# Transposing softmax weights on VectorE with a DMA exchange in a self-attention kernel

## The diff under test

p is no longer transposed by TensorE. GpSimd writes it in two halves of 32 columns (`p_norm[:, :, j]`), and VectorE transposes its 32 x 32 blocks twice, into `p_off` and into `p_t`; for the blocks off the diagonal four DMAs overwrite half of `p_t` with blocks of `p_off` from the other 32 partitions. The result of the attention now lies, for tiles of odd `e`, in the other half of the partitions, so v is used where it is, and x Wr of odd tiles is brought to the other half by two DMAs (`swap_r`) in place of GpSimd's four copies of v (`swap_v`). The store becomes four DMAs. The attention's matmuls are done in two passes, between those of the scores, and scores and attention get tiles of their own in PSUM in place of `parts`.

```diff
-        v_swapped = sb("v_swapped", [P, R, C, 2, D])
+        ev = sb("ev", [P, R, C, 5, 2, D])
...
+        p_off = sb("p_off", [P, 2, 2, S, C * T])
+        p_t = sb("p_t", [P, 2, 2, S, C * T])
...
+        s_ps = ps("s_ps", [P, C, 2 * T, M])
+        att_ps = ps("att_ps", [P, 2, C, 2 * D])
...
+            def swap_r(n, r):
+                sp.wait_ge(prod_copied, n * 2 * C + 2 * C)
+                for o in range(2):
+                    sp.dma_start(ev[o * M:(o + 1) * M, r, :, 4].rearrange("p c h d -> p c (h d)"),
+                                 ev[(1 - o) * M:(2 - o) * M, r, :, 2].rearrange("p c h d -> p c (h d)"))\
+                      .then_inc(r_moved[r], 16)
+            def swap_p(n, r):
+                sp.wait_ge(p_turned, n * 2 + 2)
+                for b in range(2):
+                    for j in range(2):
+                        of, to = b * M + (1 - j) * S, b * M + j * S
+                        sp.dma_start(p_t[to:to + S, r % 2, 1 - j].rearrange("p i g -> p (i g)"),
+                                     p_off[of:of + S, r % 2, j].rearrange("p i g -> p (i g)"))\
+                          .then_inc(p_moved[r], 16)
             def store(n, r):
                 sp.wait_ge(y_ready, n * C + C)
-                sp.dma_start(out_chunks[n], y_out[:, r].rearrange("p c h e d -> p (c h e) d"))\
-                  .then_inc(y_stored[r], 16)
+                for e, of, to in ((0, 0, 0), (0, 1, 1), (1, 0, 1), (1, 1, 0)):
+                    sp.dma_start(out_chunks[n][to * M:(to + 1) * M, e::2],
+                                 y_out[of * M:(of + 1) * M, r, :, :, e].rearrange("p c h d -> p (c h) d"))\
+                      .then_inc(y_stored[r], 16)
             def step(n, k, r):
+                if past(n, 1) and exists(n - 1):
+                    swap_r(n - 1, (r - 1) % R)
+                    swap_p(n - 1, (r - 1) % R)
                 if exists(n + 3) and exists(n + 3 + R):
                     reload(n + 3 + R, (r + 3) % R)
...
             def await_attend(n, k, r):
-                pe.wait_ge(pt_copied, n + 1)
-                pe.wait_ge(v_moved, n * 4 + 4)
+                pe.wait_ge(p_moved[r], k * 64 + 64)
...
+            def attend(n, r, second):
+                if second:
+                    pe.wait_ge(att_begun, n * 4 + 4)
+                    pe.sem_inc(att_resumed, 1)
                 for c in range(C):
+                    for e in range(2):
+                        for b in range(2):
+                            h, o, half = b ^ second, b ^ e, slice(b * M, (b + 1) * M)
+                            last = pe.matmul(att_ps[o * M:(o + 1) * M, h, c, e * D:(e + 1) * D],
+                                             p_t[half, r % 2, :, :, c * T + 2 * h + e].rearrange("p j i -> p (j i)"), ev[half, r, c, 1 + 2 * e, h],
+                                             start=True, stop=True)
...
-            def transpose_p(n, r):
-                pe.wait_ge(p_ready, n + 1)
-                for c in range(C):
-                    for h in range(2):
-                        last = pe.transpose(pt_ps[c][:, h], p_norm[:, r % 2, c, 2 * h:2 * h + 2].rearrange("p a b -> p (a b)"),
-                                            ident[:])
-                last.then_inc(pt_ready, 1)
...
+                for second in range(2):
+                    if scored:
+                        score(n + 1, (r + 1) % R, second)
+                    if attended:
+                        attend(n - 2, (r - 2) % R, second)
...
-            def copy_pt(n, r):
-                dve.wait_ge(pt_ready, n + 1)
...
-                dve.tensor_copy(p_t[:, r % 2].rearrange("p c h m -> p c (h m)"), parts[:, 2:4, 0]).then_inc(pt_copied, 1)
+            def transpose_p(n, k, r):
+                dve.wait_ge(p_ready, n + 1)
...
+                for turned in (p_off, p_t):
+                    dve.transpose(turned[:, r % 2].rearrange("p j i g -> p j g i"),
+                                  p_norm[:, r % 2].rearrange("p j c t i -> p j (c t) i")).then_inc(p_turned, 1)
+            def add_residual(n, k, r, c):
+                dve.wait_ge(att_ready, n * 4 + 4)
+                if c == 0:
+                    dve.wait_ge(r_moved[r], k * 32 + 32)
...
                 if exists(n - 3):
-                    add_residual(n - 3, (r - 3) % R, 0)
-                if exists(n - 2):
-                    copy_pt(n - 2, (r - 2) % R)
-                if exists(n - 3):
-                    add_residual(n - 3, (r - 3) % R, 1)
+                    add_residual(*at(n, k, r, -3), 0)
+                    add_residual(*at(n, k, r, -3), 1)
+                if past(n, 1) and exists(n - 1):
+                    transpose_p(*at(n, k, r, -1))
...
-                        pool.tensor_copy(v_swapped[e * M:(e + 1) * M, r, c], ev[(1 - e) * M:(2 - e) * M, r, c, 1, e])\
-                            .then_inc(v_moved, 1)
```

More of the change, by code:

```diff
@@ L70, in recommender_self_attention @@
         t_sb = sb("t_sb", [P, 2, C, N])
-        ev = sb("ev", [P, R, C, 2, 2, 2, D])
-        v_swapped = sb("v_swapped", [P, R, C, 2, D])
+        ev = sb("ev", [P, R, C, 5, 2, D])
         shifted = sb("shifted", [P, 2, C, T, M])
@@ L77, in recommender_self_attention @@
         row_inv = sb("row_inv", [P, 2, C, T, 1])
-        p_norm = sb("p_norm", [P, 2, C, T, M])
-        p_t = sb("p_t", [P, 2, C, 2, P])
+        p_norm = sb("p_norm", [P, 2, 2, C, T, S])
+        p_off = sb("p_off", [P, 2, 2, S, C * T])
+        p_t = sb("p_t", [P, 2, 2, S, C * T])
         y_pre = sb("y_pre", [P, 2, C, 2, 2 * D])
@@ L105, in recommender_self_attention @@
         x_loaded = [sem(f"x_loaded_{s}") for s in range(R)]
-        v_awaited = sem("v_awaited")
-        v_moved = sem("v_moved")
+        p_moved = [sem(f"p_moved_{s}") for s in range(R)]
+        r_moved = [sem(f"r_moved_{s}") for s in range(R)]
         y_stored = [sem(f"y_stored_{s}") for s in range(R)]
@@ L125, in recommender_self_attention @@
         p_ready = sem("p_ready")
-        pt_ready = sem("pt_ready")
-        pt_copied = sem("pt_copied")
+        p_turned = sem("p_turned")
         att_begun = sem("att_begun")
+        att_resumed = sem("att_resumed")
         att_ready = sem("att_ready")
@@ L191, in _ @@
             for s in range(R):
-                sp.wait_ge(y_stored[s], 16 * len(range(s, PAIRS, R)))
+                sp.wait_ge(y_stored[s], 64 * len(range(s, PAIRS, R)))
         @block.tensor
@@ L198, in keep_warm @@
                 for _ in range(n):
-                    pe.matmul(att_ps[0][0][:, 0:P], warm[:], warm[:], start=True, stop=True)
+                    pe.matmul(att_ps[:, 0, 0, 0:P], warm[:], warm[:], start=True, stop=True)
             pe.wait_ge(warm_ready, 1)
@@ L205, in _ @@
             for n in range(2):
-                last = pe.transpose(parts[:, 2, 0, n * D:(n + 1) * D], w_in[:, n, :], ident[:])
+                last = pe.transpose(t_ps[:, 1, n * D:(n + 1) * D], w_in[:, n, :], ident[:])
             last.then_inc(w_t_ready, 1)
@@ L243, in await_score, with score @@
                     pe.wait_ge(shift_ready, n)
-            def score(n, r, second, attended):
+            def score(n, r, second):
                 if second:
                     pe.wait_ge(s_begun, n * 4 + 4)
-                    if attended:
-                        pe.wait_ge(att_begun, n * 4 - 8)
                     pe.sem_inc(s_resumed, 1)
@@ L256, in score @@
                         d, rows = slice(a * M, (a + 1) * M), slice(t * P + b * M, t * P + (b + 1) * M)
-                        last = pe.matmul(s_ps[c][b * M:(b + 1) * M, t], xt[d, r, c, rows], t_sb[d, r % 2, c, rows],
+                        last = pe.matmul(s_ps[b * M:(b + 1) * M, c, t], xt[d, r, c, rows], t_sb[d, r % 2, c, rows],
                                          start=not second and t == 0, stop=bool(second), skip_group_check=True)
@@ L262, in await_attend @@
             def await_attend(n, k, r):
-                pe.wait_ge(pt_copied, n + 1)
-                pe.wait_ge(v_moved, n * 4 + 4)
+                pe.wait_ge(p_moved[r], k * 64 + 64)
                 if past(n, 1):
                     pe.wait_ge(y_added, n * C)
-            def attend(r, scored):
+            def attend(n, r, second):
+                if second:
+                    pe.wait_ge(att_begun, n * 4 + 4)
+                    pe.sem_inc(att_resumed, 1)
                 for c in range(C):
-                    for h in range(2):
[L271 to L278, removed]
@@ L280, in transpose_p @@
-            def transpose_p(n, r):
-                pe.wait_ge(p_ready, n + 1)
-                for c in range(C):
-                    for h in range(2):
-                        last = pe.transpose(pt_ps[c][:, h], p_norm[:, r % 2, c, 2 * h:2 * h + 2].rearrange("p a b -> p (a b)"),
-                                            ident[:])
-                last.then_inc(pt_ready, 1)
+                    for e in range(2):
[4 more added lines that the diff above has]
+                                             start=True, stop=True)
```

(46 more changed lines are left out.)

## The computation

```python
q, k, v, r = (jnp.einsum('bmd,de->bme', x, W) for W in (Wq, Wk, Wv, Wr))
scores = jnp.einsum('bme,bne->bmn', q, k)
alphas = jax.nn.softmax(scores, axis=2)
new_e = jnp.einsum('bmn,bne->bme', alphas, v)
return jax.nn.relu(r + new_e)
```

## Where the time went without the edit

| what | before |
|---|---|
| time, median of 3 runs | 901.04 us (900.51 to 902.23) |
| the profiled execution: time, span | 901.68 us, 899.9 us |
| granted TensorE clock, mean | 0.998 |
| busy TensorE / VectorE / ScalarE / GpSimd | 886.2 / 675.4 / 732.4 / 678.7 us |
| DMA queue q1, share of 16 engines | 71.3% |
| longest wait of VectorE: row_max for the scores | 188.0 us in 128 waits |
| longest wait of ScalarE: t_sb for t | 149.7 us in 128 waits |

### Its profile

How to read it: one execution, slowest core, us unless ns; L and a number is a source line. 1 busy time by engine, 2 the same in 40 slices (tenths; PEclk the granted TensorE clock), 3 DMA queues, 4 the chain that set the end, 5 groups by cost and what they waited for, 6 DMA issues and landing times.

```text
span 899.9 us, 45682 instructions
## 1 busy us (share of the span) xinstructions
PE 886.2 (98%) x16664; PEld 820.2 (91%) x16664; DVE 675.4 (75%) x1155; ACT 732.4 (81%) x1413; POOL 678.7 (75%) x1030
## 2 busy tenths in 40 slices
PE   8999999999999999999999999999999999999995
PEld 7999999999999999999999999999999999999994
DVE  5677777777777777777777777777777777777774
ACT  6888888887888888788878888887888888788874
POOL 4887777777777777777777777777777777777772
PEclk9999999999999999999999999999999999999999
DMA  9877777767776776777677677767776776777533
GB/s 157 142 156 167 148 147 153 166 140 155 158 153 143 156 167 140 151 155 160 142 155 163 147 147 155 164 140 153 157 156 145 157 163 141 150 158 157 120 94 120
DMA packets 666271, 134.95 MB, mean 150 GB/s; under 512 B 534656, under 2 KB 666240, under 8 KB 666240
## 3 DMA queue, kind: packets, MB, share of 16 engines
q1 hardware_dynamic: 664752, 134.19, 71.3%
q10 hardware_dynamic: 1488, 0.33, 0.2%
HBM read 67.37 MB, written 67.11 MB: 149 GB/s over the span
## 4 chain that ended last, share of the span: by engine, by line
PE 98%; ACT 1%; DVE 0%; POOL 0%; ACTq 0%; issue 0%; DVEq 0%
PE parts L257 16%; PE prod L232 14%; PE prod L237 13%; PE prod L233 13%; PE parts L274 12%; PE parts L285 8%; PE t_ps L219 7%; PE t_ps L221 7%; PE t_ps L220 7%; DVE y_pre L447 0%; POOL xt_lo L493 0%; ACT y_out L363 0%; PE parts L199 0%; ACT L330 0%; ACTq L325 0%
## 5 line engine op out<-in xcount | busy, mean ns | idle before, releaser
L493 POOL TENSOR_TENSOR xt_lo<-xt,xt_hi 128x512 fp32r<-128x512 f32 x255 | 323.8, 1292 | 92.7 <-ACT xt_hi L338 92.7
L232 PE MATMUL prod<-w_hi,xt_hi 128*128 128x256 f32 x1024 | 289.3, 283 | 0.7 <-ACT ev L350 0.7
L233 PE MATMUL prod<-w_lo,xt_hi 128*128 128x256 f32 x1024 | 288.5, 282 | 0.0
L237 PE MATMUL prod<-w_hi,xt_lo 128*128 128x256 f32 x1024 | 288.5, 282 | 0.0
L523 POOL COPY v_swapped<-ev 64x256 f32<-64x256 f32 x512 | 202.8, 396 | 100.1 <-POOL v_swapped L523 63.1
L350 ACT COPY ev<-prod 128x512 f32<-128x512 f32 x512 | 273.0, 588 | 0.9
L344 ACT COPY t_sb<-t_ps 128x512 f32<-128x512 f32 x256 | 150.3, 587 | 150.5 <-PE t_ps L221 149.7
L416 DVE TENSOR_REDUCE row_max<-parts 128x8 f32<-128x512 f32 x128 | 88.6, 692 | 188.0 <-PE parts L257 188.0
L232 PEld LDWEIGHTS prod<-w_hi,xt_hi 128*128 128x128 f32 x1024 | 194.0, 189 | 14.6 <-ACT ev L350 0.9
L233 PEld LDWEIGHTS prod<-w_lo,xt_hi 128*128 128x128 f32 x1024 | 194.3, 190 | 9.4
L237 PEld LDWEIGHTS prod<-w_hi,xt_lo 128*128 128x128 f32 x1024 | 194.5, 190 | 0.0
(11 more groups left out here) (34 smaller groups left out, 982.1 us busy)
## 6 DMA issues: line engine op xcount, KB each, us to landing
out_dram<-y_out SPq DMA_DIRECT2D x128, 512.0 KB, 3.5
x_in<-in_r_x_dram SPq DMA_DIRECT2D x508, 128.0 KB, 2.7
x_in<-in_r_x_dram SPq DMA_DIRECT2D x6, 64.0 KB, 2.7
x_in<-in_r_x_dram ACTq DMA_DIRECT2D x2, 64.0 KB, 2.6
w_in<-in_L_rec_Wk_dram ACTq DMA_DIRECT2D x1, 64.0 KB, 2.0
w_in<-in_L_rec_Wq_dram SPq DMA_DIRECT2D x1, 64.0 KB, 2.3
w_in<-in_L_rec_Wr_dram ACTq DMA_DIRECT2D x1, 64.0 KB, 2.8
w_in<-in_L_rec_Wv_dram ACTq DMA_DIRECT2D x1, 64.0 KB, 3.0
```

The source lines that it names most:

```text
L232: pe.matmul(prod[:, h, e], xh, w_hi[:], start=True, stop=False)
L233: pe.matmul(prod[:, h, e], xh, w_lo[:], start=False, stop=False)
L237: last = pe.matmul(prod[:, h, e], xl, w_hi[:], start=False, stop=True)
L493: pool.tensor_tensor(xt_lo[:, r, c], xt[:, r, c], xt_hi[:, r, c], ALU.subtract).then_inc(xt_lo_ready, 1)
```

## Timing with the edit

Run time went up by 46.5%.

The changed kernel takes 1320.8 us (1319.16 to 1321.23), the kernel before 901.31 us in the same comparison: 1.465 times the time, 95% interval 1.4625 to 1.4676. The profiled execution has a span of 1318.8 us.

What follows compares the result with a forecast made beforehand. TensorE was taken to bound the kernel: 901 - 72 = 829 us, with VectorE just under it at some 6.4 us a step; a little added for collisions gave 842 us, between 828 and 895.

Steps and rivals of the forecast that it cites:

- 72 us saved on TensorE: Four p transposes of a step (line 285) go: 8% of the chain, 0.56 us in each of 128 steps.
- which I expect to fit: SyncE's queue issues 14 transfers a step for 5; expected to fit, with no time given.
- the 6.47 us that TensorE was to need: TensorE's step without the p transposes: 901 - 72 = 829 us if TensorE alone bounds the kernel.
- The slack that the prediction gave p's path: p is turned some 4.5 us into a step and needed at the end of the next, over 6 us later.
- the rival: VectorE's p transposes, writing 32 bytes apart, double to 1.31 us: step 7.5 us, about 960 us; slower by over 0.2%: 0.17.
- VectorE's step at 6.4 us: VectorE's 5.55 us, less p's 0.68 us copy, plus 1.31 us for two transposes: 6.2, with handovers some 6.4.
- 689 to 882 us of work in the DMA queue: DMA queue's 642 us plus 47 us scaled by packets or 240 us by bytes; nearer the first expected.
- GpSimd: GpSimd loses its four swaps a step, and had time to spare; no time saved was given.

## Looking back

### Why the prediction was wrong

The prediction was 842 us, faster, from 72 us saved on TensorE; the kernel took 1320.8 us, 1.465 times the time before.

**The main cause: the number of transfers that one queue issues.** The change raises SyncE's transfers from 5 to 14 a step. In the changed kernel their issuing takes 9.41 us of a step of 10.19 us, with only small instructions of the queue between, while TensorE's work needs under 7 (6.73 us a step in a run with nine of the 14 transfers, where TensorE was full). Nine 2 KB transfers a step that nothing reads, added to the kernel before with its computation unchanged, made 1302.03 us of 901.55. Moving only the four loads of the changed kernel to ScalarE's queue, with all bytes kept, brought 1320.8 down to 1013.39 us.

**The step that failed.** The prediction took the issuing of 14 transfers for 5 at no cost: "which I expect to fit". No number stood behind it, though the trace before had one: 2.48 us for four loads and 0.41 us for the store. At the loads' 0.62 us, 14 issues are 8.7 us, above the 6.47 us that TensorE was to need and above the step of before. That estimate alone would have turned the forecast to slower, at 128 x 8.7 = 1114 us or more. It was still short of the 10.2 us that the runs showed: the new stores take 0.79 us each, and some 0.8 us of small instructions stand between the groups. Being small saved nothing: each 32 KB swap of p takes 0.62 us, each 128 KB swap of x Wr 0.66. The slack that the prediction gave p's path, over 6 us from its transposes to its use, was real only for a queue with free time; p lay 9 us before its swap was issued.

The Trainium skill says in "DMA: Bandwidth & Descriptors", section "Issuing engines are not separate DMA queues", that issuing from several engines "will only save the time on the sequencer it takes to initiate the DMA, which is usually small relative to the DMA itself." This trace agrees on both counts, 0.6 to 0.8 us to issue against 1.8 us (p) and 2.5 us (store) to landing. But landings overlap and issues on one queue do not, so here the small time was the limit, and saving a part of it was worth 307 us.

**The gain on TensorE was right in direction and mis-sized.** The 72 us for the four p transposes that go were read from a share of 8% in the chain. From start to start in the timeline they take 0.41 us of a step's 6.86, or 52 us. With one store, and without the exchanges and the strides of p, the kernel took 858.76 us, 0.9528 of the time before (0.9511 to 0.9545): 43 us less, a step of 6.50 us. Part of the 52 us went into the attention, 1.04 us a step in two passes where it was 0.88 in one, while the scores lost 0.12. The change's own layout takes another 0.2 us a step, since TensorE's weights of p lie 32 bytes apart (210 ns a load for 133). So even with free transfers its TensorE step would be near 6.7 us.

**VectorE: the condition of the rival came nearly true, its price did not.** The prediction put VectorE's step at 6.4 us; its way to end slower was that writing 32 bytes apart doubles a p transpose to 1.31 us, which would make the step 7.5 us and the time 960. A p transpose took 1.20 us against 0.69 for x, and with contiguous output 0.70 and 0.67. But the two run overlapped, 1.02 us from start to start, and VectorE is busy 856.0 us in all, 6.7 us a step; behind SyncE's 10.2 us none of it counted. The time went the way that this rival forecast, but not by its path. With contiguous output alone the kernel took 1335.0 us, no less than the changed kernel. The Trainium skill ("SBUF — State Buffer", note on cachelines under "Door 1: The DMA port swizzle") says that each access that crosses to a new 16-byte line pays a penalty. The trace agrees for writes of VectorE (1.20 us for 0.69) and for weight loads of TensorE (210 ns for 133), both 32 bytes apart.

**DMA volume.** The prediction expected 689 to 882 us of work in the DMA queue, nearer the first. 69.6% of 1318.8 us is 918, just above the range; with the loads issued by ScalarE, on a queue of their own, the two queues' 44.3% and 41.0% of 1011.6 us make 863, near its top. That is where scaling by bytes had put it (882), and not scaling by packets (689). It still did not bind: the same transfers fitted into those 1013.39 us.

**GpSimd** was to lose its four copies of v a step, with time to spare, and that was right: its busy time fell from 678.7 to 473.5 us, off the path.

What stays open: why two swaps of x Wr take 1.82 us to issue (median) behind one 512 KB store and 1.32 us behind four stores of 128 KB. It is part of why one store in place of the change's four gave 1084.81 us where counting issues had given 970.

### What to carry to other kernels

Before adding transfers, multiply their number in a step by the time that one issue takes on that queue in the trace, the small ones too, and compare the sum with the step; merge transfers, or put them on a queue with free time, if it comes near. A DMA that replaces work of an engine is not free because DMA bandwidth is left: the issuing queue has a busy time of its own, and data that is ready waits behind what stands ahead of it there, 9 us in this kernel. Take the gain of removing an instruction from start-to-start times in the timeline, and look at what the new layout does to the operands of those that stay.

### What the runs showed of the hardware that was not expected

- A transfer of 2 KB (32 partitions x 64 bytes) held SyncE's queue some 0.63 us (0.69 on average, with the one that follows the store), one of 32 KB 0.62 us, and loads of 128 KB 0.62 us.
- A transfer's cost to the queue can fall on those behind it: of the transfers right behind a 512 KB store the second took 1.05 to 1.12 us to issue in the median step, in three kernels, where the same kind of transfer otherwise took 0.59 to 0.63. In the kernel before, where the queue rested 3.5 us behind the store, the next four loads took 2.35 us, for 2.46 in the changed kernel behind swaps of 32 KB.
- Writing 32 bytes apart took VectorE's 128 x 512 transpose from 0.69 to 1.20 us, and reading weights 32 bytes apart took TensorE's 64 x 64 load from 133 to 210 ns.
- TensorE's granted clock went with its waits: in the changed kernel it was 1.00 (2.4 GHz) between 607.21 and 608.60 us and 0.51 (about 1.2 GHz) between 614.10 and 617.30, after TensorE had stood idle for 2.04 us up to 612.65. The long time does not need it: with nine small transfers added to the kernel before, the mean clock was 0.978 and the time 1302.03 us.
